# Attention over causal key blocks: a unit's heads two by two, half-unit row maxima, output products by query halves, compact roots

**Trace summary.** The page is one execution under the profiler, slowest core; times in us unless marked ns, Lnnn a source line. Parts: engine busy times, 40 slices in busy tenths (PEclk is TensorE's granted clock), DMA queues, the critical chain, the costliest instruction groups (busy, mean ns, idle before and its releaser), DMA issues. The chain is left out here.

```text
span 632.7 us, 13111 instructions; the slowest of 8 cores (630.0 to 632.7 us)
## 1 busy us (share of the span) xinstructions
PE 563.9 (89%) x5249; PEld 190.0 (30%) x5249; DVE 521.7 (82%) x632; ACT 453.9 (72%) x935; POOL 94.5 (15%) x172
## 2 busy tenths in 40 slices
PE   4999985776998899989999999999999999899876
PEld 1223422322343332323233233323333333222243
DVE  0355666899789999999999999999999998874376
ACT  1365263255477787888888888899988988899656
POOL 9003224112232010202002001002002001100200
PEclk9999988579899999999999999999999999999999
DMA  8900334310001100000000000000000200000001
GB/s 235 335 21 1 74 57 67 67 39 6 2 6 44 27 8 2 6 2 4 4 3 6 1 2 7 2 2 7 2 2 6 89 2 2 17 2 1 0 1 54
DMA packets 11517, 19.21 MB, mean 30 GB/s; under 512 B 2732, under 2 KB 9432, under 8 KB 11328
## 3 DMA queue, kind: packets, MB, share of 16 engines
q1 hardware_dynamic: 11024, 17.65, 10.6%
q10 hardware_dynamic: 432, 0.72, 0.5%
HBM read 14.67 MB, written 3.59 MB: 29 GB/s over the span
## 5 line engine op out<-in xcount | busy, mean ns | idle before, releaser
L1338 ACT ACTIVATE probs<-scores 128x512 f32<-128x512 f32 (+5 forms) x733 | 351.8, 543 | 91.4 <-PE scores L1387 82.3
L450 DVE TENSOR_REDUCE part_max<-max_scores 128x2 f32<-128x1024 f32 (+3 forms) x378 | 392.9, 1105 | 20.0 <-PE max_scores L377 11.7
L1417 PE MATMUL out_acc<-probs,v_keys 128*32 128x256 f32 (+4 forms) x2704 | 217.8, 394 | 3.8 <-ACT probs L1338 1.9
L377 PE MATMUL max_scores<-k_rows,q_rows 64*128 64x512 bf16 (+5 forms) x784 | 146.4, 374 | 27.9 <-DVE part_max L450 25.8
L1387 PE MATMUL scores<-q_rows,k_rows 64*128 64x512 bf16 (+5 forms) x733 | 147.2, 357 | 4.7 <-ACT probs L1338 3.6
L1417 PEld LDWEIGHTS out_acc<-probs,v_keys 128*32 128x32 f32 (+1 forms) x2704 | 53.6, 108 | 96.0 <-issue 57.3
L1387 PEld LDWEIGHTS scores<-q_rows,k_rows 64*128 64x128 bf16 (+1 forms) x733 | 48.5, 94 | 96.5 <-ACT probs L1338 82.0
L377 PEld LDWEIGHTS max_scores<-k_rows,q_rows 64*128 64x128 bf16 (+1 forms) x784 | 37.6, 95 | 118.1 <-DVE part_max L450 80.0
L1280 POOL TENSOR_SCALAR_AFFINE_SELECT probs<-probs 128x256 f32<-128x256 f32 (+1 forms) x104 | 42.2, 410 | 136.5 <-ACT probs L1338 135.9
L879 DVE TENSOR_TENSOR gated<-gate,image_then_tokens 128x448 f32<-128x448 f32 x36 | 24.0, 711 | 35.2 <-ACT gate L829 31.4
L829 ACT ACTIVATE gate<-max_scores,consts 128x448 f32<-128x448 f32 x36 | 21.1, 632 | 27.9 <-PE max_scores L747 21.7
(11 more groups left out here) (207 smaller groups left out, 359.4 us busy)
## 6 DMA issues: line engine op xcount, KB each, us to landing
image_then_tokens<-in_x SPq DMA_DIRECT2D x4, 754.0 KB, 14.7
image_then_tokens<-in_x SPq DMA_DIRECT2D x4, 580.0 KB, 13.1
q_rows<-q_parts_dram SPq DMA_DIRECT2D x36, 56.0 KB
consts<-in_constants SPq DMA_DIRECT2D x1, 1792.0 KB, 20.7
q_parts_dram<-q_st SPq DMA_DIRECT2D x7, 168.0 KB, 2.7
k_rows<-k_parts_dram SPq DMA_DIRECT2D x36, 28.0 KB
heads_dram<-image_then_tokens SPq DMA_DIRECT2D x40, 18.0 KB
rotated_then_sums<-heads_dram SPq DMA_DIRECT2D x6, 112.0 KB
```

What stands on the lines that cost most here:

```text
L377: last = nc.tensor.matmul(x.max_scores[to:to + m, n % M_RING, v, 0:keys], x.q_rows[half(v), g, p, q0:q0 + m], x.k_rows[half(v), g, k0:k0 + ...
L450: nc.vector.tensor_reduce(x.part_max[0:m, u % 2, i, :, p, c], x.max_scores[0:m, n % M_RING, :, 0:keys], AX_X, ALU.max).then_inc(x.max_used, 1)
L1338: nc.scalar.activation(probs[0:keys, k % P_RING, s, o:width[t]], banks[bank_of[n]][0:keys, o:width[t]], ACT.Exp, scale=float(HD) ** -0.5). ...
L1417: last = nc.tensor.matmul(out_acc[VW * s:VW * s + VW, lo:hi], v_keys[0:keys, g, j, v], probs[0:keys, k % P_RING, s, lo:hi], start=(j == 0 ...
```

**Old kernel.**

- median of 3 runs: 636.47 us (634.41 to 637.09)
- profiled execution: 634.41 us, span of the slowest core 632.7 us
- spans of the cores: 630.0 to 632.7 us
- PE busy: 563.9 us (89%)
- DVE busy: 521.7 us (82%)
- ACT busy: 453.9 us (72%)
- POOL busy: 94.5 us (15%)

**Computes.**

```python
t = unfold3x3(x)                                   # 64 channels, 56 x 56 image
h = (t * sigmoid(relu(t @ W1 + b1) @ W2 + b2)) @ W3 + b3
h = concatenate([h, txt])                          # 3136 + 128 = 3264 tokens of 64
n = layernorm(h)
q, k, v = n @ Wq.T, n @ Wk.T, n @ Wv.T             # 8 query heads, 4 key/value heads, 8 wide
q, k = rotary(q), rotary(k)
p = softmax(q @ k.T / sqrt(8) + causal)            # 3264 x 3264 for each head
h = h + (p @ v) @ Wo.T
n = layernorm(h)
w = n @ wr + br                                    # top 1631 tokens by w go on
h = h + n + scatter(w_sel * (gelu(n_sel @ w1 + b1) @ w2 + b2))
```

**Patch.** A step is now two heads (those with the same place p in their pairs) by two key blocks; a unit goes through all its key blocks for p = 0 and then through all for p = 1. From unit 8 on, each half's row maxima are a group with its own deadline, split, turn and copies. The four column groups of an output product hold two value heads by two halves of the queries, instead of four heads. On a diagonal block whose first query lies in the second half, only the second half's two column groups have work. The plan of the last steps is moved: the side products begin 19 steps before the end instead of 30. For tiles 0 and 1 the variances go through memory to a 112-partition layout, the inverse root is taken there, and comes back through memory, spread over the channels; tile 2 keeps the wide form. The last group's output projection takes six products instead of two.

```diff
+SPLIT_FROM = 8
...
-ROUTES_BEFORE_END = (9, 6, 2)
-SIDES_BEFORE_END = (30, 28, 26, 24, 21, 19, 16, 14, 12)
+ROUTES_BEFORE_END = (4, 3, 1)
+SIDES_BEFORE_END = (19, 18, 17, 14, 13, 12, 9, 8, 7)
...
+for u in range(SPLIT_FROM, NU):
+    MAX_OPS[u] = [op for p in range(2) for op in MAX_OPS[u] if op[3] == p]
+
+MAX_GROUPS = [(u, None) for u in range(SPLIT_FROM)] + [(u, p) for u in range(SPLIT_FROM, NU) for p in range(2)]
+
+def group_of(op):
+
+    return MAX_GROUPS.index((op[0], None if op[0] < SPLIT_FROM else op[3]))
+
+GROUP_LAST = [[op for op in MAX_OPS[u] if p is None or op[3] == p][-1] for u, p in MAX_GROUPS]
+
+def group_before(n):
+
+    u, p = MAX_GROUPS[n]
+    if u - 2 < SPLIT_FROM:
+        return u - 2
+    return MAX_GROUPS.index((u - 2, 1 if p is None else p))
+
+def row_copies(n):
+
+    u, p = MAX_GROUPS[n]
+    return MAX_PARTS * (2 if unit(u)[1] == QT - 1 and p != 1 else 1)
+
+def rows_place(n):
+
+    u, p = MAX_GROUPS[n]
+    return u % 2, p or 0
+
+def rows_until(n):
+
+    return 16 * sum(row_copies(m) for m in range(n + 1) if rows_place(m) == rows_place(n))
...
+        if p is None:
+            last = nc.vector.tensor_reduce(x.row_max[:, u % 2, i:i + k],
+                                           x.part_max[:, u % 2, i:i + k].rearrange("p i v h c -> p i (v h) c")[:, :, :, 0:c],
+                                           AX_X, ALU.max)
...
-        STEPS = [(u, j) for u, (g, t) in enumerate(UNITS) for j in range(-(-(begin[t] + width[t]) // P))]
-        DIAGONAL = [k for k, (u, j) in enumerate(STEPS) if j * P >= begin[UNITS[u][1]]]
-        first_step = [min(k for k, (v, j) in enumerate(STEPS) if v == u) for u in range(NU)] + [len(STEPS)]
+        STEPS = [(u, p, i) for u, (g, t) in enumerate(UNITS) for p in range(2) for i in range(-(-(begin[t] + width[t]) // P) // 2)]
+        assert all(-(-(begin[t] + width[t]) // P) % 2 == 0 for t in range(QT))
+
+        def pair(k, q):
+
+            u, p, i = STEPS[k]
+            j = 2 * i + q
+            return u, p, j, max(0, j * P - begin[UNITS[u][1]]), min(P, S - j * P)
+
+        def diagonal_pair(k, q):
+
+            u, p, j, o, keys = pair(k, q)
+            return j * P >= begin[UNITS[u][1]]
+
+        DIAGONAL = [(k, q) for k in range(len(STEPS)) for q in range(2) if diagonal_pair(k, q)]
+        first_step = [min(k for k, (v, p, i) in enumerate(STEPS) if v == u) for u in range(NU)] + [len(STEPS)]
+        group_step = [first_step[u] if p != 1 else (first_step[u] + first_step[u + 1]) // 2 for u, p in MAX_GROUPS]
         began = [0]
-        for u, j in STEPS:
-            t = UNITS[u][1]
-            began.append(began[-1] + width[t] - max(0, j * P - begin[t]))
-
-        LAST_DIAGONAL = DIAGONAL[-(-(-width[QT - 1] // P))]
+        for k, (u, p, i) in enumerate(STEPS):
+            began.append(began[-1] + width[UNITS[u][1]] - (pair(k, 0)[3] + pair(k, 1)[3]) / 2)
+
+        TOTALS_AT = len(STEPS) - 4
...
-                due = [(needed[u] - given, exp_until[max(0, first_step[u] - LEAD)] - now) for u in range(waiting[taken][0], NU)]
+                head = waiting[taken]
+                due = [(needed[n] - given, exp_until[max(0, group_step[n] - LEAD)] - now)
+                       for n in range(group_of(head) if len(head) == 4 else head[0], len(MAX_GROUPS))]
...
+        for k, (stage, m) in side_at.items():
+            if stage == 2 and m < CTILES - 2:
+                transfers += [(began[k + 1], 4, m), (began[k + 2], 7, m), (began[k + 4], 5, m), (began[k + 5], 6, m)]
...
+                def invert_root(m):
+
+                    v, y, product = last.compact[:, m], last.root[:, m], last.product[:]
+                    dve.wait_ge(last.compact_loaded[m], 16)
+                    root_step(nc.vector.tensor_scalar(y.bitcast(I32), v.bitcast(I32), -0.5, float(ROOT_SEED), ALU.mult, ALU.add))
+                    for _ in range(ROOT_ITERATIONS):
+                        root_step(nc.vector.tensor_tensor(product, y, y, ALU.mult))
+                        root_step(nc.vector.scalar_tensor_tensor(out=product, in0=product, scalar=-0.5, in1=v, op0=ALU.mult, op1=ALU.mult))
+                        root_step(nc.vector.scalar_tensor_tensor(out=y, in0=product, scalar=1.5, in1=y, op0=ALU.add, op1=ALU.mult))
+                    nc.vector.sem_inc(last.rooted, 1)
+
                 def normalise_tile(m):
+
+                    dve.wait_ge(last.roots_spread[m], 16 * HALVES)
+                    nc.vector.tensor_tensor(deviation[:, m], centred[:, m], deviation[:, m], ALU.mult).then_inc(last.normed_ready, 1)
+
+                def normalise_whole_tile(m):
...
                 assert CTILES == 4
                 normalise_heads(0)
-                normalise_heads(1)
                 dve.wait_ge(last.weights_ready, 1)
                 nc.vector.tensor_copy(last.centred_weights[:], centred_weights_ps).then_inc(last.weights_copied, 1)
                 residual(0)
                 square_centred(0)
+                copy_variance(0)
+                normalise_heads(1)
+                residual(1)
+                invert_root(0)
+                square_centred(1)
+                copy_variance(1)
                 normalise_heads(2)
-                copy_variance(0)
                 normalise_tile(0)
-                residual(1)
-                square_centred(1)
-                normalise_heads(3)
-                copy_variance(1)
-                normalise_tile(1)
                 residual(2)
                 square_centred(2)
+                invert_root(1)
                 copy_variance(2)
-                normalise_tile(2)
+                normalise_heads(3)
+                normalise_tile(1)
+                normalise_whole_tile(2)
...
-                def outputs(k, part):
-
-                    u, j = STEPS[k]
+                def outputs(k, q):
+
+                    u, p, j, o, keys = pair(k, q)
                     g, t = UNITS[u]
-                    o = max(0, j * P - begin[t])
-                    keys = min(P, S - j * P)
-                    if part == 0:
-
-                        for n, (which, blocks) in enumerate(LAST_TILE_PARTS):
-                            if which == "v" and j == blocks[0] and g == 0:
-                                pe.wait_ge(max_used, slot_of[PROJECTED, n] + 1)
-                        pe.wait_ge(bank_read, score_bank[k, GH - 1] + 1)
-                        if k in DIAGONAL:
-                            pe.wait_ge(p_masked, 2 * (DIAGONAL.index(k) + 1))
-                        if j == 0 and u >= 1:
-                            pe.wait_ge(o_copied, u)
-                    middle = max(o, width[t] // 2) if k < TAIL else width[t]
-                    lo, hi = ((o, middle), (middle, width[t]))[part]
-                    if lo < hi:
-                        for s in range(GH):
-                            v = s % GKV
-                            last = nc.tensor.matmul(out_acc[VW * s:VW * s + VW, lo:hi],
-                                                    v_keys[0:keys, g, j, v],
-                                                    probs[0:keys, k % P_RING, s, lo:hi],
-                                                    start=(j == 0 and part == 0), stop=ends(k),
-                                                    skip_group_check=True)
-                        if hi == width[t]:
-                            last.then_inc(p_used, 1)
-                    if part == 1 and ends(k):
-                        pe.wait_ge(p_used, k + 1)
-                        nc.tensor.sem_inc(o_ready, 1)
-
+                    for n, (which, blocks) in enumerate(LAST_TILE_PARTS):
+                        if which == "v" and j == blocks[0] and g == 0 and p == 0:
+                            pe.wait_ge(max_used, slot_of[PROJECTED, n] + 1)
+                    pe.wait_ge(bank_read, score_bank[k, GKV * q + GKV - 1] + 1)
+                    if (k, q) in DIAGONAL:
+                        pe.wait_ge(p_masked, DIAGONAL.index((k, q)) + 1)
+                    if j == 0 and p == 0 and u >= 1:
+                        pe.wait_ge(o_copied, u)
+                    half_width = width[t] // 2
+                    for h in range(2):
+                        lo, hi = max(o, h * half_width), (h + 1) * half_width
+                        if lo >= hi:
+                            continue
+                        to = TILE // 2 * p - h * half_width
+                        for v in range(GKV):
+                            row = VW * (2 * h + v)
+                            last_product = nc.tensor.matmul(out_acc[row:row + VW, to + lo:to + hi],
+                                                            v_keys[0:keys, g, j, v],
+                                                            probs[0:keys, k % P_RING, GKV * q + v, lo:hi],
+                                                            start=(j == 0), stop=(q == 1 and k + 1 in part_ends),
+                                                            skip_group_check=True)
+                    if q == 1:
```

(102 more changed lines are left out.)

158 lines of the change are left out of this document (81 added, 77 removed).

**Outcome.** Change in run time: +1.5%.

The changed kernel takes 646.08 us (median), against 635.86 us for the kernel before on the same chip: a ratio of 1.0149, 95% interval 1.0101 to 1.0197, so 1.5% slower. A difference from the changed kernel is good to some 3 us, half the width of that interval. The kernel before was timed again beside each group of experiments, with means of 635.5 to 635.8 us, so the groups can be held against each other. The profiled execution took 644.67 us, with a span of 642.9 us on its slowest core (636.6 to 642.9).

A forecast was written before the change was run, and what follows sets the result against it. From 220 to about 530 us VectorE was taken to set the pace, ScalarE and TensorE close behind. The terms summed as 636 - 13 + 6 + 1 = 630 us; the forecast was 629 us, between 614 and 642.

The forecast's parts named there:

- allowance for the shorter tail: End of attention: same side work with memory round trips in a shorter tail; 1 us for stalls and the projection's extra products.
- the compact roots keep VectorE's tail short: VectorE's tail: the compact roots only keep it short and gain nothing by themselves.
- 13 us gained: Middle: half-unit maxima let 11 more steps run while VectorE still reduces; 13 us counted, against 20 were VectorE the only limit.
- the 2.2 us foretold: Middle: with some 144 steps where 133 were, a step can fall to about 2.2 us, not to VectorE's 2.1.
- added 6 us: Later diagonal key blocks: two column groups of four cost TensorE about 13 us, perhaps half covered, so 6 us back.
- The way to a slower kernel: TensorE already limits the middle, the diagonal costs 13 us less what maxima cover, tail stalls: about 645 us; slower given 0.24.

**Why the prediction was wrong.**

It said 629 us, between 614 and 642, and gave faster by over 0.5% a chance of 0.56; the kernel takes 646.08 us and is 1.5% slower. (Its terms add up to 630 us; nothing hangs on the difference.)

The step that failed is its allowance for the shorter tail: 1 us for stalls and for the last projection's extra products, though the same side work (output projection, centring, variance and inverse roots of the first three token tiles) now had 19 steps before the end of attention instead of 30, with trips through memory in it. The runs put some 11 us in its place: with the inverse roots left out the mean time falls from 645.3 to 634.0 us. Both the kernel before and the changed one have VectorE make a chain after its last row maximum: reciprocals, residuals, squares and inverse roots of three token tiles, step by step in turn with TensorE. Before, this chain lasts from 527.3 to 576.7 us (49.4 us), and the router's product of the third tile comes at 587.0 us, 10 us later. After the change it lasts from 542.25 to 590.29 us (48.0 us), but the attention after the last maximum is 11 steps shorter: 63 us before (527.3 to 590.6 us), 44 us in the changed kernel with the roots left out (543.7 to 587.8 us). So the chain now ends later than the work it runs beside. TensorE takes its instructions in order, reaches the products that need the second and third tile, stands still for 1.70 and 4.33 us, and holds the last exponentials and output products back.

The Trainium skill, "PSUM — Partial Sum Buffer", section "Engine vs sequencer instructions", states that matmuls start and complete in program order. The trace agrees: the next score product starts at 591.94 us, after the router's product at 590.35 us.

The main cause, VectorE's chain outlasting the attention, is shown by leaving work out. With no inverse roots for the three tiles, and every output product kept, the kernel takes 633.94 us, and the last of the 14 attention units, counted between the copies that end the units' outputs, 52.0 us on every core instead of 59.1 to 61.1 us. With only the third tile's root left out, the last thing in the chain, which VectorE takes in the wide form, it takes 637.94 us. So that root alone is worth some 8 us (means of 645.3 and 637.5 us), and the compact roots of the first two tiles with their trips another 3.5 us once it is gone. With the two router products issued after the last output product it takes 642.46 us, because the finish then waits for the same chain. The other part of the allowance, the last projection's extra products, was not far off: with no roots the part after the last copy takes 42.7 us at the least, against 42.1 us before.

That the compact roots keep VectorE's tail short was half right. VectorE is busy 33.84 us in its chain where it was 41.33 us, so 7.5 us of work is gone; but it idles 14.2 us there (48.04 - 33.84) where it idled 8.1 us (49.39 - 41.33): 3.4 us for the roots to come back from memory and about 9 us, 6.7 before, for TensorE's products at their fixed places. Of 7.5 us saved, the chain keeps 1.4.

The Trainium skill, "DMA: Bandwidth & Descriptors", section "Anatomy of one DMA — SWDGE (gpsimd) path", fits a transfer issued from GpSimd by about 2.0 us whatever its size, plus its bytes at 436 GB/s. Here, in a queue of SyncE, the store of 3.5 KB of roots lands 3.5 us after its issue for the first tile and 1.8 us for the second; the two 112 KB transfers that spread the second tile's roots land 3.7 and 4.8 us after theirs, more than the 2.3 us of an estimate by that fit of the Trainium skill, which is for another issuer, and there the measurement decides. From the second tile's last compact root to its use 7.2 us pass (574.55 to 581.72 us).

The prediction counted 13 us gained because the last row maxima may come 11 steps later. This had the right mechanism and the wrong size. Units 7 to 13 take 304.3 us instead of 311.9 us, and VectorE waits more for TensorE; but over their 134 steps the mean step falls from 2.33 us only to 2.27 us, not to the 2.2 us foretold. The 7.6 us come from units 7 to 10 alone, which hold 128 reductions for row maxima instead of 143: on core 0 from 156.0 us (228.89 to 384.88) to 146.1 us (230.20 to 376.34), that is 9.9 us. Units 11 to 13 hold 133 instead of 123 and are 2.2 us longer. And six reductions that were put off now run in the last unit, with three side products that lay in the unit before it. With no wait at a router product this unit takes 52.0 us, 3.3 us more than before, and TensorE is busy for 51.0 us of it (44.9 of 48.7 us before); how the 3.3 us divide is not shown. Net 4.3 us instead of 13.

The prediction added 6 us because on the later diagonal blocks the output products use two column groups of four. In units 7 to 13 they were not there. With the same products but row maxima by whole units, these units take 312.1 us against 311.9 us before; with these products cut to half their columns in the changed kernel they take 303.6 us against 304.3 us, so 0.7 us shows of some 4 us of TensorE's time taken out. For the last unit, which TensorE nearly fills, their price was not measured.

The way to a slower kernel that the prediction named (nothing gained in the middle, most of 13 us lost on the diagonal, and side work that stalls the tail) came out near the time, 645 us, by the last of its clauses; that the sum fits is luck. That the middle gains nothing is refuted by the 304.3 us, and that the diagonal costs most of 13 us finds no more than the 0.7 us.

**What to carry to other kernels.**

When a change lets one stage end later, look at what follows on the same engine: measure that chain from its first to its last instruction, and hold it against the work that will still be there to cover it. Here the rows were there before the change: 49.4 us of chain, some 63 us of attention to hide it (527.3 to 590.6 us), and 20 us about to be taken away (11 steps of 1.86 us, the pace of the last steps). Shortening busy time in a chain that alternates with another engine, or with memory, gave back little here, 1.4 of 7.5 us, because the waits between the pieces grew.

**What the runs showed of the hardware.**

A wait in TensorE's sequence can cost more than its length when the clock falls behind it. On the slowest core of the kernel before the granted clock stays at 1.00 from 580 to 630 us. In the changed one it is 0.51 from 590 to 600 us on the slowest core, about the lower of the two levels (1.2 GHz for 2.4 GHz), after TensorE was busy only 4.32 us of the 10 us before that. The same 24 product records take 2.71 us there and 1.52 us on a core whose clock is at 1.00 in that stretch. This line is the other core's, to hold against the 2.71 us above:

```profile
591.88 1.52 PE L1533 MATMUL out_acc<-probs,v_keys 128*32 128x224 f32 x24
```

Not every core fell so far: that other core shows 0.83 from 580 to 590 us and 1.00 after. The part after the last copy takes 48.0 us on the first of these cores and 43.0 us on the second, but on the first the clock falls once more in it, to 0.68 from 610 to 620 us and 0.81 from 620 to 630 us, so the 5 us are not the price of one fall. With no roots and so no wait, the slowest core's clock stays at 1.00 from 580 to 600 us and the last unit takes the same 52.0 us on all eight cores; from 600 to 610 us it is 0.85 on that core and 0.71 on another. So the clock also falls without such a wait, and what part of the 11 us it makes up is not shown.

A batch of 256-column output products holds TensorE about as long with two column groups at work as with four: 0.55 us (450.20 to 450.75 us) in the changed kernel, against 0.57 us (401.40 to 401.97 us) in the kernel before.
